# Where context tiles are split at a block's end, and where VectorE forms the last value piece's low part

### Which function is being tuned?

```python
q = (query @ wq).reshape(bs, sq, HQ, DK).transpose(0, 2, 1, 3)
k = (key @ wk).reshape(bs, sk, HKV, DK)        # key = value = context [1, 6272, 512]
v = (value @ wv).reshape(bs, sk, HKV, DV)
...
q = apply_rope(q, pos)
k = apply_rope(k, curr_seq_pos + jnp.arange(sk))
scores = jnp.einsum('bhqd,bhkd->bhqk', q, k) / scale
attn = jax.nn.softmax(scores + m[:, None, :, :], axis=-1)
out = jnp.einsum('bhqk,bhkd->bhqd', attn, v)
return out @ wo
```

### What was edited?

ScalarE's list, last unit of a block, slot 0: tiles 2 and 3 are split ahead of v_hi of piece 2, tiles 4 and 5 ahead of the turned probabilities and v_hi of piece 3. VectorE's list: in the last unit tiles 2 and 3 are split ahead of v_low of piece 2, tiles 4 and 5 in slot 0 instead of slot 1; and in every unit v_low of piece 3 leaves the end of slot 0 and stands in slot 1 behind the first masked minimum.

```diff
@@ ScalarE, slot s == 0
-                    split_ctx(0, 0, 1)
+                    split_ctx(0, 0, 1, 2, 3)
                     act_v_hi(act, b, g, 2)
-                    split_ctx(0, 2, 3)
+                    split_ctx(0, 4, 5)
                     act_pt(act, h, 0)
                     act_v_hi(act, b, g, 3)
-                    split_ctx(0, 4, 5)
@@ VectorE, both slots
                 if prev:
                     acc_scale(h - 1, ph)
                 mask_scores(b, g, s, 0)
-                split_ctx(1, 4, 5, 6)
+                if s == 1:
+                    v_low(b, g, 3)
+                split_ctx(1, 6)
@@ VectorE, end of slot s == 0
                     fill(1)
                     if prev:
                         acc_add(h - 1, ph)
-                    split_ctx(0, 0, 1)
+                    split_ctx(0, 0, 1, 2, 3)
                     fill(2)
-                    split_ctx(0, 2, 3)
-                    fill(3)
+                    split_ctx(0, 4, 5)
```

### Where does the old version spend its time?

How to read it: one execution, slowest core, us unless ns; L and a number is a source line. 1 busy time by engine, 2 the same in 40 slices (tenths; PEclk the granted TensorE clock), 3 DMA queues, 4 the chain that set the end, 5 groups by cost and what they waited for, 6 DMA issues and landing times.

```text
span 1040.4 us, 17289 instructions
## 1 busy us (share of the span) xinstructions
PE 938.9 (90%) x6152; PEld 874.2 (84%) x6152; DVE 738.2 (71%) x1449; ACT 598.1 (57%) x971; POOL 325.0 (31%) x268
## 2 busy tenths in 40 slices
PE   5999999999999999999999999999999999998000
PEld 4999998999999999999989999899999999765000
DVE  6476668776777777678787668877677777522777
ACT  3465757667767658666676766766676666510000
POOL 3463543322333331333322233323233333000201
PEclk9999999999999999999999999999999999999555
DMA  9658474443455334464444436345345556450000
GB/s 285 130 119 171 99 165 70 109 92 55 98 90 94 84 71 89 93 112 72 73 98 86 91 73 107 68 98 102 57 86 93 122 136 149 112 179 1 0 0 5
DMA packets 256787, 99.74 MB, mean 96 GB/s; under 512 B 210432, under 2 KB 248192, under 8 KB 256704
## 3 DMA queue, kind: packets, MB, share of 16 engines
q1 hardware_dynamic: 256704, 98.66, 45.2%
HBM read 47.11 MB, written 0.13 MB: 45 GB/s over the span
## 4 chain that ended last, share of the span: by engine, by line
PE 77%; DVE 10%; ACT 4%; POOL 4%; issue 3%; DMA 1%; SPq 1%; DVEq 0%; ACTq 0%; POOLq 0%
PE p_kv L454 15%; PE p_kv L456 15%; PE p_kv L455 15%; PE p_s L454 4%; PE p_o L454 4%; PE p_o L456 4%; PE p_o L455 4%; PE p_s L456 4%; PE p_s L455 4%; PE p_kv L644 3%; POOL kt_lo L881 2%; PE p_f L498 2%; DVE tt L1260 2%; DVE sums L1264 2%; PE p_kv L584 1%
## 5 line engine op out<-in xcount | busy, mean ns | idle before, releaser
L876 POOL TENSOR_TENSOR rc<-rc,rs 128x448 f32<-128x448 f32 x112 | 131.7, 1175 | 382.5 <-DVE rs L1027 382.4
L455 PE MATMUL p_kv<-wv_lo,ct_hi 128*128 128x256 f32 x784 | 222.0, 283 | 0.0
L454 PE MATMUL p_kv<-wv_hi,ct_hi 128*128 128x256 f32 x784 | 221.9, 283 | 0.0
L456 PE MATMUL p_kv<-wv_hi,ct_lo 128*128 128x256 f32 x784 | 221.8, 283 | 0.0
L881 POOL TENSOR_TENSOR kt_lo<-rc,kt_hi 128x448 fp32r<-128x448 f32 x112 | 152.6, 1363 | 152.1 <-ACT kt_hi L708 152.1
L1043 DVE SCALAR_TENSOR_TENSOR planes<-scores,planes 128x896 f16<-128x896 f32 x112 | 124.6, 1113 | 88.9 <-ACT planes L734 88.0
L454 PE MATMUL p_kv<-ct_hi,wk_hi 128*128 128x448 f32 x448 | 166.0, 371 | 7.9 <-DVE ct_lo L996 7.9
L456 PE MATMUL p_kv<-ct_hi,wk_lo 128*128 128x448 f32 x448 | 164.5, 367 | 0.0
L455 PE MATMUL p_kv<-ct_lo,wk_hi 128*128 128x448 f32 x448 | 164.4, 367 | 0.0
L455 PEld LDWEIGHTS p_kv<-wv_lo,ct_hi 128*128 128x128 f32 x784 | 150.5, 192 | 0.4
L454 PEld LDWEIGHTS p_kv<-wv_hi,ct_hi 128*128 128x128 f32 x784 | 150.4, 192 | 0.5
(11 more groups left out here) (142 smaller groups left out, 1741.2 us busy)
## 6 DMA issues: line engine op xcount, KB each, us to landing
ctx_raw<-in_ctxT SPq DMA_DIRECT2D x49, 256.0 KB, 3.7
stage<-in_wq SPq DMA_DIRECT2D x16, 512.0 KB, 6.5
turned<-planes SPq DMA_TRANSPOSE x224, 3.0
cos_sb<-in_cosT SPq DMA_DIRECT2D x7, 448.0 KB, 3.7
sin_sb<-in_sinT SPq DMA_DIRECT2D x7, 448.0 KB, 4.6
mask_sb<-in_mask SPq DMA_DIRECT2D x14, 224.0 KB, 3.7
wo_ct<-in_wo SPq DMA_DIRECT2D x1, 2304.0 KB, 13.8
stage<-in_wk SPq DMA_DIRECT2D x4, 512.0 KB, 3.7
```

The costliest lines, as they stand in the source:

```text
L454: nc.tensor.matmul(out, w_hi, x_hi, start=start, stop=False)
L455: nc.tensor.matmul(out, w_hi, x_lo, start=False, stop=False)
L456: return nc.tensor.matmul(out, w_lo, x_hi, start=False, stop=stop)
L876: nc.gpsimd.tensor_tensor(rc[:, i % 2, 0:HB], rc[:, i % 2, 0:HB], rs[:, i % 2, 0:HB], ALU.add).then_inc(k_rotated, 1)
```

### How long did it take before?

| | before |
|---|---|
| median of 3 runs | 1042.12 us (1041.84 to 1042.85) |
| profiled execution, its own time | 1042.17 us |
| its span | 1040.4 us |
| PE (matmul) busy | 938.9 us, 90% |
| DVE (VectorE) busy | 738.2 us, 71% |
| ACT (ScalarE) busy | 598.1 us, 57% |
| POOL (GpSimd) busy | 325.0 us, 31% |
| chain that ended last, PE's share | 77% |
| chain, DVE's share | 10% |

### Did it help?

The kernel now needs 1.0% less time.

| | before | changed |
|---|---|---|
| median of 5 runs each | 1042.53 us | 1031.84 us (1031.36 to 1032.20) |
| ratio, 95% interval | | 0.9895 (0.9884 to 0.9905) |
| profiled execution, its own time | 1042.17 us | 1031.36 us |
| its span | 1040.4 us | 1029.6 us |

The kernel became 10.7 us faster. The forecast was 5.9 us and the range ended at 1035.2, so the direction was right and the size wrong.

What follows compares the result with a forecast made beforehand. TensorE was taken to bound the kernel where the change acts; six block ends at about 0.98 us gave 5.9 us, 1042.1 less 5.9 being 1036.2 us. Predicted was 1036.4 us, range 1035.2 to 1039.4.

Steps and rivals of the forecast that it cites:

- what bounds the kernel, and what the chain is: Whole block: TensorE busy 120.90 of 122.00 us; at block ends both large waits hang on VectorE's v_lo, mask, ct_lo, k_rope.
- k_rope's shift at about 1.7 us: Block end, VectorE: mask near 529.3, v_lo near 530.4, one ct_lo and k_rope near 531.5, some 1.7 us earlier.
- only its idle 1.1 us a block can be won: Whole block, 521 to 643 us: TensorE is busy 120.90 of 122.00 us, so only the idle rest can be gained.
- the term of six ends at 0.98 us: Six block ends: closing the waits for ct_lo and kt_lo gains about 0.98 us each, 5.9 us in all.
- the two named waits: Block end, TensorE: 0.39 us idle for the last ct_lo and 0.59 us for kt_lo; both should close.
- Block 0's start isn't touched: Start of block 0: the change does not affect it; no gain or loss was counted there.
- ordinary units neither win nor lose: Ordinary units: v_lo moves behind the mask into a wait for TensorE's key piece; its readers come pieces later; nothing gained.
- The feared case: All 28 units: later v_lo delays k_rope, TensorE waits about 0.15 us for kt_lo; 4 us lost, about 1046; slower 0.04.

### Why the time fell by 10.7 us where 5.9 were forecast

**The main cause.** At the end of each block TensorE was held three times by one chain of VectorE's work: scores that waited for the first masked minimum (the mask), a key piece that waited for the last ct_lo (low part of a context tile), and the next unit's scores that waited for kt_lo (low part of the keys). The change brings k_rope, on which the rest of that chain hangs, 1.86 us earlier, and TensorE's next scores come 1.82 us earlier. Counted from matmul start to matmul start, five block ends gave 1.83 us each, the first 0.8, and a query projection in block 0 gave 1.2. That is 11.2 us, of which 10.8 are left in the span.

**Right: what bounds the kernel, and what the chain is.** The prediction said that TensorE bounds each block and that the lost time hangs on VectorE's sequence v_lo, mask, ct_lo, k_rope. With only v_low moved, only the context tiles moved, and only tiles 4 and 5 early beside v_low, k_rope came 1.08, 1.20 and 1.19 us earlier, and the next unit's scores 1.06, 1.16 and 1.07 us. With the whole change it was 1.86 and 1.82. In the three partial kernels TensorE's next scores are still held behind kt_lo, so the gain at a block's end is the shift of k_rope. With the whole change that hold is gone, VectorE stands idle 0.24 us ahead of k_rope for TensorE's key piece, and the gain is all that TensorE had lost there. The prediction had k_rope's shift at about 1.7 us.

**Wrong: "only its idle 1.1 us a block can be won", and with it the term of six ends at 0.98 us.** The prediction had a shift of 1.7 us and cut it to 0.39 + 0.59, the idle times listed for the two named waits. The step that failed is this cap; an end measured 1.83 us. Two things were missed. Each gap is longer than its idle row: matmuls start every 0.20 us but are listed as 0.37 long, so a gap from start to start of 0.76 us, 0.56 of them lost, shows as 0.39 idle. And a third wait, scores behind the mask, had no idle row of a matmul at most ends: its matmul started 0.49 us after the last, 0.28 late, and the one behind it another 0.11. TensorE's weight loads, listed apart, did have rows for it: 2.6 us in five waits from 130 to 900 us. The page has the same in one number: TensorE's busy time fell by 3.9 us for the same 6152 matmuls. The Trainium skill, in Perfetto Trace Analysis, section Tensor Engine Instruction (MATMUL, LD_WEIGHTS), says that the end of a TensorE instruction is estimated from its size and not observed; the traces agree, since back-to-back rows overlap by 0.16 us. With only the context tiles moved, both named waits had left the list, the scores behind the mask came no earlier than before and were held 0.50 us, and an end gained only 1.16 us. That is how the third wait is shown to be real. In the sum this step is five ends at 1.83 instead of 0.98 us, 4.3 us more than forecast, and a first end that gave 0.2 us less.

**Wrong: "Block 0's start isn't touched."** In block 0 a query projection stands between pieces and waits until the accumulator is scaled, which v_low had stood ahead of. A wait of 0.91 us for it was in the profile at 53 us, outside the stretch from which the prediction took its waits; it went, and 1.2 us with it. With v_low put back ahead of the mask in all but the last unit of each block, the wait returned at 1.0 us, the span was 1.3 us longer than the changed kernel's, and the kernel took 1032.65 us.

**Right: ordinary units neither win nor lose, after block 0.** That same kernel and the changed one keep step to within 0.15 us from 60 us on, though v_low stands in a different place in three units of four. The feared case, that a later v_low delays the next keys in every unit, did not occur: in ordinary units the next unit's scores start 0.27 to 0.30 us after TensorE's spread of the factor, the work just ahead of them, before the change and after it.

**Neither part alone, nor one part in half, is enough.** Only v_low moved took 1035.53 us: the kt_lo wait stayed at 3.2 us. Only the context tiles moved took 1035.89 us: the mask stayed where it was. Moving v_low and tiles 4 and 5 but not 2 and 3 took 1035.05 us: four splits then stood in a row ahead of the mask. The intervals of these three times overlap; their traces tell them apart. The gains of the two parts (7.5 and 7.1 us against 1043.0 for the kernel before on the same chip) sum to more than the 10.7 us of the whole change. At one block's end they are 1.06 and 1.16 us, where TensorE had only 1.83 us to win, since both shorten the same chain.

**What stays open.** Why the first block end gave 0.8 us and not 1.8 was not tried; there the changed kernel's scores wait 0.4 us for the mask and come 0.64 us later against the matmuls ahead of them than in the kernel before, and 0.4 us of the hold behind kt_lo is left. Of the partial kernels, the one with only v_low moved was forecast 1.5 us too slow, and the one with v_low and tiles 4 and 5 moved 2.1 us: I had placed waits for ct_hi between VectorE's splits that the traces don't have.

### What carries over to other kernels?

Take the price of a TensorE wait from start to start of neighbouring matmuls, less their uninterrupted spacing, and not from the idle time listed; look also for waits that have no idle row, where an engine that is called busy runs fewer instructions per microsecond, and at the waits of its weight loads, which are listed apart. When a chain on another engine holds the bound engine several times, estimate the gain as the shift of the chain's last shared link, and cap it by the sum of all the holds measured in this way. Count one-time stretches at the start too: an instruction moved in every unit also moves where the list there holds something extra.

### What did the runs show of the hardware?

In the profiled execution of the kernel with only the context tiles moved, TensorE's granted clock was 1.00 (2.4 GHz) from 40 to 55 us, 0.50 (1.2 GHz) from 56 to 61, and 1.00 again over 64 to 150 us. Before it fell TensorE had been busy 10.00 of 10 us (40 to 50 us), 3.21 of 4 (50 to 54 us, with the query projection's wait) and 2.00 of 2 (54 to 56 us). It put 3.2 us on that execution by matched starts. The kernel before and the one with v_low late only in the last units have the same wait (0.9 and 1.0 us) at the same place with the clock at full in their profiles, so the wait alone doesn't settle it.

At the block's end shown, GpSimd's kt_lo took 1.99 us before and 2.00 us in the changed kernel beside VectorE's work, where its median is 1.17 us; 24 of the 112 in either kernel took 2.0 us, one in every unit from 168 us on. VectorE's two l_run updates, one element per partition, took 2.22 us beside it, where most take 0.22 us each. The rows look as if the two engines took turns. In the kernel before, kt_lo started at 539.25 beside VectorE's 1.09 us op of 539.13 and ended at 541.24, and the first l_run update, started at 540.14, ended at 541.25. The second ended at 542.37, and GpSimd's next instruction (rc, from 541.20) at 542.35. That rc starts only when the slow kt_lo ends, and the kt_lo that the next unit's scores need comes out of it. So some 0.8 us (1.99 less 1.17, an estimate) lie on the chain to the scores in both kernels; no run moved them. The Trainium skill, in GPSIMD Engine Reference, section 1. Specifications, has the two engines share their way to SBUF, with contention when VectorE's instruction has two SBUF inputs; the durations fit that, but no run here separated it from another cause.
